# A four-network GNN kernel: the nodes' own rows in two buffers, a later transpose, a bias by TensorE, another GpSimd turn

## The edit

Own rows get two buffers, OWN and F4, used in turn with a semaphore each, in C1, C2, S1, S2, GA and GZ: the load for quad n+2 is issued after comb of quad n. In S2 the transposes of GN for quad n-1 come on TensorE after the sums and carries of quad n+1, no longer amid its tiles; ScalarE's copies of them and of the rows move accordingly, and the table store runs two quads behind. In C2 the bias b2 is no longer added to XIN by VectorE: a TensorE matmul of ones with the bias opens the sums in PSUM. In GZ GpSimd scales the own rows, in a program written out quad by quad; the scatters take their indices from idx_dst directly, and the copy into idx_slot falls away; VectorE makes the four S matrices of a quad in one operation.

```diff
-        own = steps("own", {k: ("rows",) for k in ("C1", "C2", "S1", "S2", "GA", "GZ")}, 16)
+        own = [Steps(sem(f"own{b}"), {k: ("rows",) for k in ("C1", "C2", "S1", "S2", "GA", "GZ")}, 16, 0, KINDS,
+                     (QUADS + 1 - b) // 2) for b in (0, 1)]
...
+        OWNS = (OWN, F4)
...
+                def load_own(n, h):
+                    used, step = {"S1": (pd, "oT")}.get(kind, (vd, "comb"))
+                    first = isinstance(n, int) and n < 2
+                    sp.wait_ge(used.sem, used.at(s, 0) if first else used.at(s, n - 2, step))
+                    w = GW if kind in ATTENDED else D
+                    sp.dma_start(OWNS[h][:, :, 0:w], quad_rows(OWN_SRC[s], quad(n))).then_inc(own[h].sem, 16)
...
-                def scatter(n, h, turn=None):
-                    Q4 = n * (-4) + 4 * LAST
-                    if turn is not None:
-                        for j in range(4):
-                            pool.wait_ge(st_o[h][j], turn * 16)
-                    g.tensor_copy(idx_slot[:, 4 * h:4 * h + 4], idx_dst[:, ds(Q4, 4)]).then_inc(m_idx, 1)
-                    alone(pool, (m_idx, n + 1), (vd.sem, vd.at(s, n, "x")))
+                def scatter(n):
+                    pool.wait_ge(vd.sem, vd.at(s, n, "x"))
                     for j in range(4):
+                        t = 4 * (LAST - n) + j
+                        g.indirect_dma_start(out, bass.IndirectOffsetOnAxis(ap=idx_dst[:, t:t + 1], axis=0),
+                                             OUTR[n % 2][:, j, 0:D], None, bounds_check=N - 1,
+                                             oob_is_err=False).then_inc(st_o[n % 2][j], 16)
...
                 if kind == "GZ":
+                    own_rows(0, 0)
+                    own_rows(0, 1)
+                    for n in range(QUADS):
+                        scatter(n)
+                        if n < LAST - 1:
+                            own_rows(n // 2 + 1, n % 2)
...
-                if KINDS[s] == "LB":
+                if KINDS[s] in ("LB", "GZ"):
                     if j == 2:
                         v.tensor_tensor(S[:, 4 * h:4 * h + 4, :], iota_row[:, :].unsqueeze(1).to_broadcast([P, 4, P]),
                                         wide(rel[:, ds(Q4, 4)], P), ALU.is_equal).then_inc(sel.sem, 4)
...
-                        step(s, n, v.tensor_tensor(XIN[:, :, :], XIN[:, :, :], on4(b2_r[:, :]), ALU.add), "bias")
...
+                        if kind == "C2":
+                            mm(PS[:, 2 * h, :], ones_bias[:, :], eb2[:, 4, :, :].rearrange("p j c -> p (j c)"),
+                               True, False)
...
+                            if kind == "S2" and at:
+                                tail_turn(s, n - 1)
...
-                            if j == 2 and kind == "S2" and at >= behind:
-                                tail_turn(s, n - behind)
```

More of the change, by code:

```diff
@@ L136, in gnn_program @@
         eb1 = sb("eb1", [P, 3])
-        eb2 = sb("eb2", [P, 4, 4, D], bf16)
+        eb2 = sb("eb2", [P, 5, 4, D], bf16)
         lnw_c = sb("lnw_c", [P, 3])
@@ L237, in gnn_program @@
         w_high, w_mid = (lend(2 * ROOM + 7200 + k * 192, 3, 64).bitcast(bf16) for k in (0, 1))
-        b_in, b_rest, b_sum = (lend(2 * ROOM + 10800 + k * 512, 4, D) for k in range(3))
-        b_high, b_mid = (lend(2 * ROOM + 12336 + k * 256, 4, 64).bitcast(bf16) for k in (0, 1))
+        b_in, b_rest, b_sum = (lend(2 * ROOM + 10800 + k * 640, 5, D) for k in range(3))
+        b_high, b_mid = (lend(2 * ROOM + 7600 + k * 320, 5, 64).bitcast(bf16) for k in (0, 1))
         is_part = lend(2 * ROOM + 9200, 3)
@@ L339, in gnn_program @@
             "C1": ("own", "comb", "h1b"),
-            "C2": ("own", "bias", "comb", "x", "stats", "aggr", "rs", "nb"),
+            "C2": ("own", "comb", "x", "stats", "aggr", "rs", "nb"),
             "S1": ("comb", "rB"),
@@ L345, in gnn_program @@
             "GA": ("den", "comb", "dene", "rden", "norm"),
-            "GZ": ("own", "den", "comb", "dene", "rden", "norm", "bias", "x")})
+            "GZ": ("den", "comb", "dene", "rden", "norm", "bias", "x")})
         pd = steps("pd", {
@@ L359, in gnn_program @@
         ad2 = steps("ad2", {"LB": ("sd", "g")})
-        BEHIND = {"S2": 1, "LB": 2}
+        BEHIND = {"S2": 2, "LB": 2}
         LATE = ("LA", "GA")
@@ L364, in gnn_program @@
         ad_e = steps("ad_e", {k: ("rT",) for k in ("LA", "LB")})
-        hself = steps("hself", {"GA": ("own",)})
+        hself = steps("hself", {"GA": ("own",), "GZ": ("own",)})
         m_p = Steps(sem("m_p"), {"mid": ("scan", "rowmax", "getmax", "rowown", "getown", "tile")}, 1, 0, ["mid"], 0)
@@ L369, in gnn_program @@
         m_a = Steps(sem("m_a"), {"mid": ("exp",)}, 1, 0, ["mid"], 0)
-        m_idx = sem("m_idx")
         def lagged(name, order, by=1):
@@ L504, in gnn_program @@
         loads += [(b_in[BIAS:BIAS + 3, l, :], a["L2_gnn_bias"][l].partition_broadcast(3)) for l in range(3)]
-        loads += [(b_in[BIAS:BIAS + 3, 3, :], a["L1_gnn_b2l"].partition_broadcast(3))]
+        loads += [(b_in[BIAS:BIAS + 3, 3, :], a["L1_gnn_b2l"].partition_broadcast(3)),
+                  (b_in[BIAS:BIAS + 3, 4, :], a["L0_gnn_b2"].partition_broadcast(3))]
         attn = [a["L3_gnn_a_src_in"], a["L3_gnn_a_dst_in"], a["L3_gnn_a_src_h"][0], a["L3_gnn_a_dst_h"][0],
@@ L777, in load_attr, with load_x @@
                     sp.dma_start(eat[:, :], EAT[:, ds(quad(n) * QR, QR)]).then_inc(eas.sem, 16)
-                def load(n):
-                    first = isinstance(n, int) and n == 0
[L781 to L790, removed]
+                def load_own(n, h):
[4 more added lines that the diff above has]
+                    sp.dma_start(OWNS[h][:, :, 0:w], quad_rows(OWN_SRC[s], quad(n))).then_inc(own[h].sem, 16)
+                def load_x(n):
+                    first = isinstance(n, int) and n == 0
+                    used = vd2 if kind == "LB" and not first else vd
+                    sp.wait_ge(used.sem, used.at(s, n) if first else used.last(s, n, "x"))
+                    sp.dma_start(XIN[:, :, :], quad_rows(X_SRC[s], quad(n))).then_inc(xin.sem, 16)
                 def store_x(n):
@@ L808, in store @@
                         sp.dma_start(quad_rows(X_DST[s], quad(n)), RB[:, :, :]).then_inc(st_x.sem, 16)
[L810 to L814, removed]
+                if kind == "LB":
                     def turn(n):
@@ L820, in turn @@
                         if at > 0:
-                            load(n)
+                            load_x(n)
                             store_x(n - 1)
@@ L827, in _ @@
                         load_attr(n)
-                    load(0)
+                    load_x(0)
                     turn(0)
@@ L837, in _ @@
                     store(LAST)
[L838 to L861, removed]
+                    continue
@@ new lines, in _, with turn @@
+                lag = {"S2": 2, "LA": 1, "GA": 1}.get(kind, 0)
+                def turn(n, h):
+                    at = n if isinstance(n, int) else 2
+                    if kind in eas.order and at < LAST - 2:
+                        load_attr(n + 3)
+                    if kind in own[h].order and at < LAST - 1:
+                        load_own(n + 2, h)
+                    if kind in xin.order and at < LAST:
+                        load_x(n + 1)
+                    store_x(n)
+                    if kind == "GZ":
+                        return
+                    if at >= lag:
+                        store(n - lag)
+                    if at == LAST:
+                        for k in range(LAST - lag + 1, LAST + 1):
+                            store(k)
@@ new lines, in _ @@
+                if kind in eas.order:
+                    for n in (0, 1, 2):
+                        load_attr(n)
+                if kind in own[0].order:
+                    load_own(0, 0)
+                    load_own(1, 1)
+                if kind in xin.order:
+                    load_x(0)
+                for n in (0, 1, 2):
+                    turn(n, n % 2)
+                with sp.Fori(1, LAST // 2 - 2) as m:
+                    turn(m * 2 + 1, 1)
+                    turn(m * 2 + 2, 0)
@@ L864, in _ @@
+                for n in range(LAST - 3, LAST + 1):
+                    turn(n, n % 2)
         @block.gpsimd
@@ L992, in messages, with own_rows @@
                                   PT[:, 0:2, ds(Q4, 4)].rearrange("p h j -> p j h")).then_inc(mprod.sem, 1)
-                def own_rows(n):
-                    Q4 = n * (-4) + 4 * LAST
-                    pool.wait_ge(own.sem, own.at(s, n, "rows"))
+                def own_rows(m, b):
+                    Q4 = m * (-8) + (4 * LAST - 4 * b)
+                    pool.wait_ge(own[b].sem, own[b].at(s, m, "rows"))
                     for h in (0, 1):
-                        oh = OWN[:, :, 64 * h:64 * h + 64]
+                        oh = OWNS[b][:, :, 64 * h:64 * h + 64]
@@ L1025, in _ @@
                 messages(1)
[L1026 to L1030, removed]
```

(83 more changed lines are left out.)

3 lines of the change are left out of this document (removed).

## The program it belongs to

```python
edge_index = jnp.stack([src, dst])
h = jnp.maximum(_layernorm(x), 0.0)
x = x + gcn2(h)          # stages C1, C2: segment_sum(norm * (x@W)[src], dst) with self loops, + b
h = jnp.maximum(_layernorm(x), 0.0)
x = x + sage2(h)         # stages S1, S2: relu(mean over edges @ wl + bl + x @ wr)
h = jnp.maximum(_layernorm(x), 0.0)
x = x + edge_gcn3(h)     # stages LA, LA, LB: messages with edge attributes, layernorm, relu
h = jnp.maximum(_layernorm(x), 0.0)
x = x + gat4(h)          # stages GA, GA, GA, GZ: softmax-weighted sums, self loops, 2 heads

def gat_layer(xf, src, dst, W, a_src, a_dst, b, heads, out_ch):   # src, dst with self loops
    h = (xf @ W).reshape(n, heads, out_ch)
    e = leaky_relu(e_src[src] + e_dst[dst], 0.2)
    p = jnp.exp(e - segment_max(e, dst, num_segments=n)[dst])
    alpha = p / (segment_sum(p, dst, num_segments=n)[dst] + 1e-16)
    return segment_sum(alpha[:, :, None] * h[src], dst, num_segments=n).reshape(n, -1) + b
```

## The kernel as it stood

| what | before |
|---|---|
| time, median of three runs | 6344.36 us |
| profiled execution: its own time / its span | 6337.75 us / 6336.0 us |
| busy in the span: PE, DVE, POOL, ACT | 72%, 60%, 56%, 43% |
| own rows awaited by DVE from the transfer in S2 (L1455) | 51.1 us |
| own rows awaited by POOL from the transfer in GA (L1000) | 330.7 us over 144 waits |
| own rows awaited by DVE from POOL in GA (L1481) | 245.3 us over 144 waits |
| bias add XIN<-XIN,b_r in C2 (L1428), one per quad | 0.69 us |
| scaling OWN<-OWN,PT in GZ on DVE (L1472), two per quad | 0.77 us the pair |
| copy idx_slot<-idx_dst in GZ on POOL (L1009), one per quad | 0.22 us |
| indirect DMA issue (L978), median of one | 947 ns |

### Profiler output for the unedited kernel

How to read it: one execution, slowest core, us unless ns; L and a number is a source line. 1 busy time by engine, 2 the same in 40 slices (tenths; PEclk the granted TensorE clock), 3 DMA queues, 4 the chain that set the end, 5 groups by cost and what they waited for, 6 DMA issues and landing times. The chain is left out here.

```text
span 6336.0 us, 129060 instructions
## 1 busy us (share of the span) xinstructions
PE 4530.5 (72%) x29783; PEld 3801.3 (60%) x29783; DVE 3780.2 (60%) x13813; ACT 2726.0 (43%) x6820; POOL 3542.5 (56%) x4340
## 2 busy tenths in 40 slices
PE   3777777777897679977999977665865876570165
PEld 2555555555786567776888866564754766570164
DVE  5666666666556863367666677535633643565576
ACT  2555555555233333355667666532332333230143
POOL 3445544444664737074757573175566567457576
PEclk9888888888897679988999988898998999895566
DMA  2444444444445755377333354493376359239543
GB/s 83 152 148 151 156 149 151 154 148 152 109 119 143 202 150 156 108 203 201 113 100 117 102 148 122 131 287 112 103 246 188 103 171 288 77 102 386 198 117 89
DMA packets 1087128, 971.55 MB, mean 153 GB/s; under 512 B 113208, under 2 KB 845962, under 8 KB 1087024
## 3 DMA queue, kind: packets, MB, share of 16 engines
q1 hardware_dynamic: 992944, 805.93, 40.3%
q0 software_dynamic: 94080, 164.48, 10.2%
HBM read 489.22 MB, written 484.70 MB: 154 GB/s over the span
## 5 line engine op out<-in xcount | busy, mean ns | idle before, releaser
L978 POOL DMA_INDIRECT G<-table,idx_all x1568 | 1555.8, 992 | 1073.3 <-issue 620.3
L1636 PE MATMUL PS<-G,S 128*128 (+2 forms) x4312 | 798.6, 300 | 4.4 <-DMA G<-table,idx_all 3.0
L978 POOL DMA_INDIRECT G<-table,idx_l x588 | 590.3, 1004 | 328.3 <-issue 177.9
L1636 PE MATMUL PS<-CR,LO 97*128 97x128 f32 (+1 forms) x4312 | 639.6, 296 | 86.1 <-ACT CR L1996 86.1
L1636 PEld LDWEIGHTS PS<-G,S 128*128 128x128 f32 x4312 | 686.2, 214 | 12.9 <-issue 3.8
L1636 PEld LDWEIGHTS PS<-CR,LO 97*128 97x128 f32 x4312 | 592.2, 210 | 151.9 <-ACT CR L1996 105.9
L1636 PE MATMUL PS<-G,FS 128*65 (+2 forms) x3234 | 515.9, 300 | 208.0 <-DVE den L1482 100.4
L1996 ACT ACTIVATE CR<-PS 65x128 f32<-65x128 f32 (+3 forms) x1078 | 289.1, 268 | 781.0 <-PE PS L1636 770.4
L928 POOL DMA_INDIRECT XIN<-in_x,idx_x x196 | 189.0, 964 | 690.8 <-ACT GN L1996 547.7
L1636 PEld LDWEIGHTS PS<-G,FS 128*65 128x65 f32 x3234 | 404.4, 151 | 274.8 <-issue 232.1
L1633 PE MATMUL PS<-ident,G 128*128 128x128 f32 x1372 | 249.7, 295 | 354.6 <-ACT G L1996 325.3
(11 more groups left out here) (315 smaller groups left out, 10270.5 us busy)
## 6 DMA issues: line engine op xcount, KB each, us to landing
table<-G SPq DMA_DIRECT2D x392, 256.0 KB, 2.8
table<-RO SPq DMA_DIRECT2D x343, 260.0 KB
table<-RO SPq DMA_DIRECT2D x245, 256.0 KB
OWN<-table SPq DMA_DIRECT2D x220, 260.0 KB
XIN<-xrows SPq DMA_DIRECT2D x196, 256.0 KB
table<-OWN SPq DMA_DIRECT2D x147, 260.0 KB, 3.4
OWN<-table SPq DMA_DIRECT2D x147, 256.0 KB
xrows<-RB SPq DMA_DIRECT2D x147, 256.0 KB
```

Source lines behind the costliest of these rows:

```text
L978: g.indirect_dma_start(G[:, t, 0:w], None, TAB[s], bass.IndirectOffsetOnAxis(ap=idx[:, t:t + 1], axis=0)).then_inc(gat[t % 4].sem, 16)
L1636: return nc.tensor.matmul(o, l, r, start=start, stop=stop)
```

## A guess before measuring

Limits were taken by stage: GA's one-buffer ring then TensorE, VectorE in C2, gathers near in S2, TensorE in C1 and S1, GpSimd in GZ. 6344 - 105 - 28 - 35 - 3 + 12 = 6185 us, range 6135 to 6240.

## On the chip

The edit saved 1.5% of the run time.

The kernel takes 6246.91 us (median of 4 runs, 6238.31 to 6251.04), beside 6345.03 us (6338.94 to 6346.38) for the kernel before, run beside it: a ratio of 0.9845, with a 95% interval of 0.9828 to 0.9862, so 98 us less. That is faster, as forecast, but lies above the range of 6135 to 6240 us.

A forecast was written before the change was run, and what follows sets the result against it.

The forecast's parts named there:

- the new limit of GA: GA stages: with two buffers TensorE, busy 4.19 us per quad, bounds next; ScalarE's copies become tight, so 4.4 us.
- GA, forecast 105 us off: Three GA stages, 147 quads: a quad falls from 5.10 us to 4.4 us, saving about 105 us.
- The ring: GA: comb, next load, GpSimd's 1.19 us scaling and comb again wait in turn on one OWN buffer, 5.10 us per quad.
- GZ, forecast 12 us more: GZ: GpSimd is back to back, about 6.5 us per quad; some 0.75 us goes, 1.19 us of scaling comes.
- the price of the scaling: GZ: scaling adds 1.19 us to GpSimd's turn; scatters may be a little shorter with fewer VectorE operations beside them.
- S2, forecast 35 us off: S2: VectorE's 51 us wait for own rows goes, but 309 us is already near the gathers' 255 us.
- C2, forecast 28 us off: C2: the bias add of 0.69 us per quad before comb leaves VectorE, busy 280 of 338 us; 28 us saved.
- the floor by the gathers: C2: gathers of about 1.04 + 0.30 us each, 5.3 us per quad, are the floor below 6.9 us.
- C1 and S1, forecast 3 us off: C1 and S1: both are bound by TensorE, so only 3 us is saved.
- The strongest way to a slower kernel: Whole kernel: another GA ring at 5.1 us, C2 and S2 gain nothing, GZ pays; about 6375 us, slower given 0.02.
- its part on GZ: GZ in the slower case: the stage pays 0.6 us per quad.
- its part on C2 and S2: C2 and S2 in the slower case: transfers only wait longer at the DMA engines.

## Review

### Why the prediction was right in its direction and wrong in its size

The kernel became 98 us faster, and the main cause is the three GA stages: there the next load of the own rows waited for comb (VectorE's add of the own rows), GpSimd's scaling for the load, and comb for the scaling, 5.13 us per quad (four tiles). With two buffers a quad takes 4.64 us, 71 us less over the stages; with the loads alone issued as late as with one buffer, GA went back to 738 us from 669 (739 before) and the kernel to 6314 us. C2, without its bias add on VectorE, gave another 43 us, and S2, with its transposes and table store moved, 22 us; GZ, with the scaling of the own rows on GpSimd, took back 32 us. The prediction was 6185 us, 62 us too low. The step that cost most was the new limit of GA, put at 4.4 us per quad; by stage:

1. **GA, forecast 105 us off by a quad of 4.4 us; 71 us.** The ring was named rightly. The next limit was missed: TensorE's 4.19 us (160.54 us in 196 us at 5.10 us per quad make 4.18) with some margin for ScalarE was taken, and VectorE was not counted, though its 3.4 us per quad hold only while GpSimd's work falls where it fell before. Before, GpSimd scaled the messages beside comb and the start of LO, one of VectorE's selection matrices, and stood waiting for the own rows while VectorE made the others, FS (three columns) and four S. With the early loads the scaling lies on FS and S: FS grew from 155 to 574 ns, S from 265 to 375 ns on average, LO shrank from 962 to 869 ns, and VectorE's busy time rose from 3.41 to 4.25 us per quad. With the loads late again it was 3.43 us. With the scaling of the messages left out (a single run) a quad took 4.37 us, close to the 4.4 us forecast, and S was back at 266 ns, while FS stayed at 564 ns under the scaling of the own rows, which was left in. With the sums in two buffers, which takes away comb's wait for TensorE's transposes, no time was gained that the runs can tell (6242 us): VectorE's busy time rose to 96% instead. The term missed by 34 us. The Trainium skill, "SBUF — State Buffer", section "Who interferes with whom", has it that VectorE and GpSimd share one pair of ports, that a VectorE operation contends for it in a two-port mode, or with two SBUF inputs against a GpSimd operation that reads SBUF, and that whoever is second waits for the whole instruction. The traces agree with it as far as they go: comb, with one input in PSUM, stayed at 0.69 us beside GpSimd's scaling, while LO, with two inputs in SBUF, took 0.96 us under GpSimd's copy of the factors against 0.68 us in GZ, and FS and S took 0.57 and 0.38 us on average under the scaling. The stretches were seen; that the port is their cause is the Trainium skill's statement, which no run here isolates.
2. **GZ, forecast 12 us more; 32 us more.** That GpSimd's turn is the limit and that moving work to it from VectorE costs time was right, although the windows had GpSimd busy 71% and VectorE 77% of GZ. With the scaling put back on VectorE and all else kept, the stage took 274 us in place of 341 and the kernel 6179 us: the move alone costs 67 us, and the dropped copy with the rest brings 35 us against before, 0.73 us per quad where 0.75 was forecast. The wrong part was the price of the scaling: 1.19 us was put in, less a discount because scatters with less VectorE work beside them would be shorter, which left 1.0 us per quad. The scatters became longer, from 1.13 to 1.21 us each, against 1.09 us with the scaling on VectorE. So the move costs 1.40 us per quad: 1.26 us for the scaling and 4 x 0.12 us in the scatters, less 0.34 us of gaps and waits that GpSimd's turn has when VectorE scales. Why the scatters became longer stays open.
3. **S2, forecast 35 us off because VectorE's 51 us of waiting for own rows go; 22 us, from another edit.** With the loads as late as with one buffer S2 stayed at 273 us. With the transposes, copies and table store in the old order and both buffers kept it took 294 us, against 295 before; the 50 us of waiting stood one operation further on, in the add into RB, the stage's result rows, put down to the store out of RB. Both transfers, the load of the own rows and the store of RB, were issued by SyncE behind the table store, where it stood 129 us in the stage for ScalarE's copy of the rows, 137 us with the old order and two buffers, and 71 us in the changed kernel. The wait named in the profile was only the first of two with that one source. The step was wrong in its mechanism, not only in size.
4. **C2, forecast 28 us off; 43 us.** The bias add stood in VectorE's chain, as said, and the early loads brought only 4.5 us of the 43. The remaining 38.5 us are 0.80 us per quad. The operation of 0.69 us was one part; it also waited 13.4 us in the stage for the transfer of XIN, the rows that it adds to, a wait that stood before comb and is gone. VectorE's busy time fell from 5.60 to 4.93 us per quad. The forecast gave less than the 49 x 0.69 us = 34 us of the add because of the floor by the gathers, 5.3 us per quad; at 5.86 us the stage stayed above it, so that discount was the error. The bias was not put back alone, and TensorE's granted clock in the stage rose too, from 0.66 to 0.79, which no run separates from it.
5. **C1 and S1, forecast 3 us off; none.** TensorE is busy 98% of C1 and 96% of S1 in the trace before, which bears out that it is the limit there; the 3 us were given without a source.
6. **What was left out:** some 16 us that came outside the marked stages in the trace after; their cause is open.

The stages' misses are 34 (GA), 20 (GZ), 13 (S2) and 3 us (C1, S1) too hopeful, less 15 us in C2: 55 us, and 71 us with what was left out. That is more than 62 us because the two traces differ by only 88 us, the medians of the runs by 98. The strongest way to a slower kernel that the prediction named, a second ring in GA at the old 5.1 us, did not come; its part on GZ, 0.6 us more per quad, did: 0.67 us. Nor did its part on C2 and S2 come, that transfers would only wait longer.

### What to carry to other kernels

Opening a ring lets the engines in it run at the same time, and their durations from the ringed trace then no longer hold: look at which GpSimd and VectorE operations never overlapped before and will now. Work is not moved to an engine because another is busier on average; what counts is which one is back to back in that stage, and here GpSimd was, behind gaps of 0.3 us that count as idle. A named wait is worth its time only if nothing else ends just behind it: the 51 us for own rows in S2 were worth 1 us by themselves. Where a wait is for a transfer, look at what the issuing queue stood for.

### What the runs showed of the hardware

- In GA VectorE's FS operation over three columns took 155 ns on average where it followed GpSimd's multiplications, and 574 ns where it lay under them; GpSimd's multiplication of the messages rose from 615 to 803 ns on average at the same time, so both sides lose.
- GpSimd's copy of the factors (128x8) went the other way, from 657 to 189 ns. Before, it ran under LO and ended as LO ended (4456.88 to 4457.53, LO from 4456.52 to 4457.48); after, it comes when LO is done (4404.60, LO to 4403.61).
- In GZ after the change the four indirect DMA issues of a quad took GpSimd 1.00, 1.45, 1.47 and 0.97 us. Beside the first ran comb and LO, beside the second the S matrices in one operation and the normalization of U, beside the third two more VectorE operations with two inputs in SBUF. The Trainium skill, "SBUF — State Buffer", section "SBUF: two separate sides", says that GpSimd, when locked out by a two-port VectorE operation, cannot write the descriptors of its DMA. The durations here don't show that rule at work: the issue of 1.47 us had only those two operations beside it, and the one of 1.00 us had LO, another with two inputs in SBUF. Which VectorE operation lengthens an issue, if one does, was not separated.
